# ScalarE empties two PSUM banks with one instruction of 1024 columns in the conv-and-inverse stage

## The chip, the core and the metric

The kernel runs on one core of one Trainium2 chip. The metric is the time of one execution on the device in microseconds (us); lower is better. A profile is taken from one further execution.

## What is computed

The reference is a small model in three parts. The first is a Fourier neural operator of four layers on 32 images of 64 x 64 points with 32 channels. In each layer

```
x1 = irfft2(mixing of the 12 x 12 low modes of rfft2(v))
x2 = einsum("bcxy,cd->bdxy", v, w_w[i]) + w_b[i]
v  = x1 + x2
v  = (v - mean) * rsqrt(var + eps) * g + b      # batch norm, then relu but for the last layer
```

Its output rows, with a text of 128 rows for each image, go through a linear attention and then a mixture of eight experts with a shared one. The change touches only the line v = x1 + x2: the inverse transform along y, the 32 x 32 channel product, the bias, and the eviction of the sum.

## The kernel before

The images lie in SBUF as `v`, 128 partitions (4 images x 32 channels) by 8 groups of 4096 positions, 32-bit. Every layer runs four stages one behind the other: the mixing of modes, the conv-and-inverse stage `phase_b`, a short chain of single-column instructions that turns the statistics into scale and shift, and (but for the last layer) the forward transform `phase_a`. The code is written out engine by engine, each engine executes its list in order, and semaphores tie the lists together; there is no scheduler. The loop over the first three layers runs on the chip, and the fourth layer is written out behind it.

`phase_b` works through 16 batches `bt`, each with four PSUM banks 0 to 3 (one for each of four groups i of images), 512 positions in a bank. In one batch TensorE issues, in this order (lines 694 to 705):

- `mixed(bt)` (line 670): for each row group r = 0 to 3 of 32 partitions, a wait on `oe_done`, then four products of 32 x 32 weights with 512 columns, one into each column group. Row group r writes bank r.
- `yinv(bt, i)` for i = 0 to 3 (line 681): six 16-bit matmuls of 256 columns that add the inverse transform into bank i; the last raises `fin_done`. Before the first of them it waits for `zl_done`, the split of this batch's transform input.
- between them `turn(bt + 1, 0)` and `turn(bt + 1, 1)` (line 659): four transposes each, which put the input of the next batch into banks 6 and 7.
- behind them, in the batches with c = bt % 4 = 0, 1, 2 of the first three quarters of the stage, 3, 3 and 2 calls of `xinv` (line 650): the inverse along x for the next quarter, six passes each, into banks 4 and 5 in turn. Even ones are evicted by ScalarE, odd ones by VectorE, both under the name `x_inverse` (lines 1048 and 1279), and the next `xinv` into the same bank waits for that eviction.

So of the 16 batches of a layer 9 are followed by `xinv` calls, 6 are followed directly by the next batch (c = 3 of the first three quarters and bt = 12, 13, 14), and bt = 15 is the last.

ScalarE copies the turned input to 16 bits (`zcopy`, line 1040, whose result VectorE's `z_low`, line 1272, completes) and evicts the four banks with the bias added (`evict`, line 1054, 128 x 512). VectorE reads every evicted piece for the statistics (`stats`, line 1285) and, behind its four `stats`, runs its share of `x_inverse`. Behind the last batch VectorE joins the statistics (line 1309), and the chain to scale and shift begins.

Of the kernel before, what the change touches and what calls it, by code (L numbers as in the profile page):

```python
# [5 lines left out]
ACT = mybir.ActivationFunctionType  # L6
# [9 lines left out]
NPOS = SX * SY  # L16
# [95 lines left out]
def build(nc, x, grid, xt, pint, pblk, txt, tables, fw, lp, qblk, qb, att, dxy, et, w1, w2, wr, b1, b2, pick, fold, rdram, out):  # L112
    ctx = ExitStack()
    with ctx:
        def sb(name, shape, dt=F32):
            return ctx.enter_context(nc.sbuf_tensor(name, shape, dt))

        def sem(name):
            return ctx.enter_context(nc.semaphore(name))

        v = sb("v", [128, G * NPOS])
# [29 lines left out]
        wblk, wb, gamma, beta = lps[:, 0:128], lps[:, 128:129], lps[:, 129:130], lps[:, 130:131]  # L152
# [60 lines left out]
        ps = ctx.enter_context(nc.psum_tensor("ps", [128, 8, 512], F32))  # L213
# [22 lines left out]
        fin_done, oe_done, bs_done = sem("fin_done"), sem("oe_done"), sem("bs_done")  # L236
# [68 lines left out]
        def batches():  # L305

            return [(4 * u + c, u, c) for u in range(4) for c in range(4)]

        def fills(u, c):

            a = sum(FILLS[:c])
            return [8 * (u + 1) + m for m in range(a, a + FILLS[c])] if u < 3 else []
# [18 lines left out]
        def settle(eng):  # L331

            eng.sem_inc(carried, 1)
# [196 lines left out]
        def _(pe):  # L530
# [112 lines left out]
            def phase_b(l):  # L643
                for r in range(4):
                    pe.wait_ge(v_stored[r], 16 * G * l + 16)
                pe.wait_ge(lp_loaded, 16 * (l + 1))
                pe.wait_ge(v_in, 128)
                pe.wait_ge(yt_done, 2 + (l + 1) * 6)

                def xinv(n):  # L650
                    u, i, kh = n // 8, (n % 8) // 2, n % 2
                    pe.wait_ge(i1e_done[n % 2], l * 16 + n // 2 + 1)
                    for j in range(3):
                        mm = pe.matmul(ps[:, IP[n % 2], 128 * j:128 * j + 128], Hs[:, 3 * kh + j, u // 2, i],  # L654
                                       ix[:, :].rearrange("p (a x) -> p a x", x=SX)[:, :, 32 * (u % 2):32 * (u % 2) + 32],
                                       start=True, stop=True)
                    mm.then_inc(i1_done, 1)

                def turn(bt, xg):
                    u, c, n = bt // 4, bt % 4, 2 * bt + xg  # L660
                    for half in range(2):
                        pe.wait_ge(i1e_done[half], 1 + l * 16 + 4 * (u + 1))
                    pe.wait_ge(zl_done, l * 32 + n + 1)
                    x0 = 8 * c + 4 * xg
                    for i in range(4):
                        mm = pe.transpose(ps[0:4 * KR, ZP[xg], 128 * i:128 * i + 128],  # L666
                                          I1o[u % 2][:, i, x0:x0 + 4].rearrange("p x k -> p (x k)"), ident[:, :])
                    mm.then_inc(t4_done, 1)

                def mixed(bt):  # L670

                    S_, o = bt // 8, 2048 * (bt // 4 % 2) + 512 * (bt % 4)
                    for r in range(4):
                        pe.wait_ge(oe_done, l * 64 + 4 * bt + r + 1)
                        settle(pe)
                        for j in range(4):
                            a = (4 * S_ + j) * NPOS + o
                            pe.matmul(ps[32 * j:32 * j + 32, r, :], wblk[32 * r:32 * r + 32, 32 * r:32 * r + 32],  # L678
                                      v[32 * r:32 * r + 32, a:a + 512], start=True, stop=False, skip_group_check=True)

                def yinv(bt, i):
                    pe.wait_ge(zl_done, 2 + l * 32 + 2 * bt + 2)
                    for xg in range(2):
                        zh, zl = (a[0:4 * KR, xg, i] for a in zbuf[bt % 2])
                        for z, table in ((zh, iy[0:4 * KR, 0:256]), (zh, iy[0:4 * KR, 256:512]), (zl, iy[0:4 * KR, 0:256])):
                            mm = pe.matmul(ps[:, i, 256 * xg:256 * xg + 256], z, table,  # L686
                                           start=False, stop=z is zl, skip_group_check=True)
                    mm.then_inc(fin_done, 1)

                for n in range(8):  # L690
                    xinv(n)
                turn(0, 0)
                turn(0, 1)
                for bt, u, c in batches():
                    mixed(bt)
                    yinv(bt, 0)
                    if bt < 15:
                        turn(bt + 1, 0)
                    yinv(bt, 1)
                    if bt < 15:  # L700
                        turn(bt + 1, 1)
                    yinv(bt, 2)
                    yinv(bt, 3)
                    for n in fills(u, c):
                        xinv(n)

                pe.wait_ge(dch, l * STEPS + 1)
                pe.matmul(ps[:, 0, 0:2], avg[:, :], agg, start=True, stop=True).then_inc(sm_done, 1)
                pe.wait_ge(dch, l * STEPS + 4)
                pe.matmul(ps[:, 1, 0:1], avg[:, :], sq, start=True, stop=True).then_inc(sm_done, 1)  # L710
# [207 lines left out]
            for k in range(NC):  # L918
                for p in range(E + 1):
                    n = k * 9 + p + 2  # L920
# [10 lines left out]
        def _(act):  # L931
            act.sem_inc(f2e_done, 2)
            act.sem_inc(x_last, 1)
            act.sem_inc(y_done, 4)
            act.sem_inc(oe_done, 4)
            act.sem_inc(h_done, 4)
            for sm_, n in ((wv_done, 4), (at_done, 6), (ve_done, 2), (gelu_done, 3)):
                act.sem_inc(sm_, n)
# [95 lines left out]
            def phase_b(l):  # L1034
                act.wait_ge(lp_loaded, 16 * (l + 1))

                def zcopy(bt, xg):
                    act.wait_ge(t4_done, 8 + l * 32 + 2 * bt + xg + 1)
                    act.wait_ge(fin_done, l * 64 + max(4 * bt, 4))
                    act.activation(zbuf[bt % 2][0][0:4 * KR, xg], ps[0:4 * KR, ZP[xg], :].rearrange("p (i n) -> p i n", i=4),  # L1040
                                   ACT.Copy).then_inc(zh_done, 1)

                def x_inverse(n):
                    u, i, kh = n // 8, (n % 8) // 2, n % 2
                    act.wait_ge(i1_done, l * 32 + n + 1)
                    if u >= 2:
                        act.wait_ge(t4_done, 8 + l * 32 + 8 * (u - 1))
                    act.activation(I1o[u % 2][:, i, :, 12 * kh:12 * kh + 12],
                                   ps[:, IP[0], 0:384].rearrange("p (k x) -> p x k", x=32), ACT.Copy).then_inc(i1e_done[0], 1)

                def evict(bt, i):
                    act.wait_ge(fin_done, 4 + l * 64 + 4 * bt + i + 1)
                    a = (4 * (bt // 8) + i) * NPOS + 2048 * (bt // 4 % 2) + 512 * (bt % 4)
                    act.activation(v[:, a:a + 512], ps[:, i, :], ACT.Identity, bias=wb).then_inc(oe_done, 1)  # L1054

                for n in range(0, 8, 2):
                    x_inverse(n)
                zcopy(0, 0)
                zcopy(0, 1)
                for bt, u, c in batches():  # L1060
                    evict(bt, 0)
                    if bt < 15:
                        zcopy(bt + 1, 0)
                    evict(bt, 1)
                    if bt < 15:
                        zcopy(bt + 1, 1)
                    evict(bt, 2)
                    evict(bt, 3)
                    for n in fills(u, c):
                        if n % 2 == 0:  # L1070
                            x_inverse(n)
                act.wait_ge(dch, l * STEPS + 5)
                act.activation(sd, var, ACT.Sqrt).then_inc(sq_done, 1)
                act.wait_ge(dch, (l + 1) * STEPS)
                act.wait_ge(oe_done, 4 + (l + 1) * 64)

            def step(l, last):
                mix(l)
                phase_b(l)
                if not last:  # L1080
                    phase_a(l)
# [110 lines left out]
        def _(dve):  # L1192
# [75 lines left out]
            def phase_b(l):  # L1268
# [11 lines left out]
                                    ps[:, IP[1], 0:384].rearrange("p (k x) -> p x k", x=32)).then_inc(i1e_done[1], 1)  # L1280

                def stats(bt, i):
                    dve.wait_ge(oe_done, 4 + l * 64 + 4 * bt + i + 1)
                    f, c = 4 * (bt // 8) + i, bt % 8
                    dve.bn_stats(st[:, (f * 8 + c) * 6:(f * 8 + c) * 6 + 6],  # L1285
                                 v[:, f * NPOS + c * 512:f * NPOS + c * 512 + 512]).then_inc(bs_done, 1)
# [356 lines left out]
```

## Time and profile before

| | |
|---|---|
| time before, median of 3 runs | 1813.81 us (1811.7 to 1815.52) |
| the profiled execution's own time | 1810.87 us |
| span of the profile, first to last instruction | 1808.9 us |
| TensorE matmul busy | 1320.3 us (73%) |
| VectorE busy | 975.0 us (54%) |
| ScalarE busy | 903.7 us (50%) |
| mean granted TensorE clock | 0.87 of full speed |

The busy times are sums over stages that differ; no engine is busy throughout. The span leaves 1.97 us of the execution's own time outside it. What sets the time of a stage is read from the order of its instructions and from what each waited for.

### The profile page before, as it was taken

The numbers are of one execution on the slowest core, as the hardware profiler recorded it, in microseconds if no ns is written. First come the engines' busy times: TensorE is split into PE (matmuls) and PEld (weight loads), VectorE is DVE, ScalarE is ACT, GpSimd is POOL, SyncE is SP. The second block draws the span as 40 slices with busy tenths as digits, with TensorE's granted clock in tenths as the row PEclk, the third lists the DMA queues.
The fourth block names the chain that finished last, engine by engine and source line by source line (L and its number), as shares of the span: only waits on it lengthen the run. The fifth ranks groups of instructions, "written<-read, shape, count | busy, mean of one in ns | idle before, by whom it ended". The sixth has DMA issues, their size and how long they took to land.

```text
span 1808.9 us, 35737 instructions
## 1 busy us (share of the span) xinstructions
PE 1320.3 (73%) x12910; PEld 858.7 (47%) x12910; DVE 975.0 (54%) x1437; ACT 903.7 (50%) x1521; POOL 117.6 (7%) x93
## 2 busy tenths in 40 slices
PE   5159976768977668987768989550795604999998
PEld 3157755657756556756557761110573402333332
DVE  4135556665556665656665662349315395545554
ACT  1135667765567765557765656320222311455553
POOL 2000000000000000000000001015201630000000
PEclk9669989979989979988989999885776855999999
DMA  4210034420024420005431011003000000000000
GB/s 80 58 47 2 2 119 171 159 80 1 2 86 163 172 90 19 2 15 208 161 104 40 2 24 29 14 33 135 0 0 1 0 0 1 1 1 1 18 0 18
DMA packets 56880, 93.10 MB, mean 51 GB/s; under 512 B 24546, under 2 KB 37426, under 8 KB 56242
## 3 DMA queue, kind: packets, MB, share of 16 engines
q1 hardware_dynamic: 42922, 40.96, 8.7%
q10 hardware_dynamic: 13824, 50.34, 7.1%
q8 instruction: 86, 1.41, 0.3%
q14 instruction: 48, 0.39, 0.1%
HBM read 32.49 MB, written 1.62 MB: 19 GB/s over the span
## 4 chain that ended last, share of the span: by engine, by line
PE 57%; DVE 16%; ACT 10%; issue 8%; another core or an unknown queue 3%; DMA 2%; POOL 1%; SPq 1%; ACTq 1%; DVEq 0%; POOLq 0%
PE ps L686 8%; PE ps L887 6%; PE ps L866 6%; PE ps L678 5%; PE ps L654 5%; PE ps L725 3%; ACT S L975 3%; ACT phase L959 3%; DVE S L1219 3%; PE ps L666 2%; PE ps L578 2%; PE ps L779 2%; PE ps L639 2%; DVE st L1285 2%
## 5 line engine op out<-in xcount | busy, mean ns | idle before, releaser
L1054 ACT ACTIVATE v<-ps,lps 128x512 f32<-128x512 f32 x256 | 173.7, 687 | 150.6 <-PE ps L686 150.6
L1182 ACT ACTIVATE v<-ps,XB 128x512 f32<-128x512 f32 x216 | 136.6, 684 | 133.0 <-PE ps L866 133.0
L1219 DVE TENSOR_TENSOR S<-ps,S 128x512 f16<-128x512 f32 x192 | 131.9, 687 | 110.5 <-ACT S L975 110.1
L1506 DVE TENSOR_TENSOR v<-v,ps 128x1024 f32<-128x1024 f32 x96 | 117.2, 1221 | 127.5 <-PE ps L875 127.4
L1285 DVE BATCH_NORM_STATS2 st<-v 128x6 f32<-128x512 f32 x256 | 163.3, 677 | 5.6 <-ACT v L1054 5.6
L589 PE MATMUL ps<-fy,S 128*128 128x48 f16 x768 | 84.8, 190 | 91.2 <-DVE S L1219 87.8
L639 PE MATMUL ps<-W,XB 128*64 128x64 f32 x1152 | 80.7, 249 | 90.9 <-ACT W L1020 78.0
L578 PE MATMUL ps<-ident,phase 128*128 128x128 f32 x768 | 133.1, 302 | 14.5 <-ACT phase L959 12.4
L975 ACT ACTIVATE S<-ps 128x512 f16<-128x512 f32 x192 | 113.6, 592 | 40.9 <-PE ps L578 39.8
L589 PEld LDWEIGHTS ps<-fy,S 128*128 128x128 f16 x768 | 63.9, 98 | 132.1 <-DVE S L1219 131.4
L654 PE MATMUL ps<-ix,phase 128*128 128x128 f32 x768 | 104.6, 289 | 27.6 <-DVE phase L1266 12.8
L959 ACT ACTIVATE phase<-v,sm 128x1024 f32 (+1 forms) x96 | 118.4, 1237 | 9.6 <-DVE sm L1325 6.8
L639 PEld LDWEIGHTS ps<-W,XB 128*64 128x64 f32 x1152 | 78.1, 162 | 94.9 <-issue 84.6
L887 PE MATMUL ps<-v,XB 128*64 128x512 f32 x432 | 116.5, 618 | 0.3 <-DVE v L1506 0.3
L866 PE MATMUL ps<-v 128*128 128x512 f16 x432 | 113.3, 385 | 3.6 <-ACT v L1182 2.5
L654 PEld LDWEIGHTS ps<-ix,phase 128*128 128x128 f32 x768 | 96.4, 199 | 32.9 <-issue 13.3
L678 PE MATMUL ps<-v,lps 32*32 32x512 f32 x2048 | 108.2, 598 | 0.0
L578 PEld LDWEIGHTS ps<-ident,phase 128*128 128x128 f32 x768 | 93.7, 153 | 15.9 <-issue 15.6
L686 PE MATMUL ps<-iy,S 96*128 96x256 f16 x768 | 100.0, 273 | 0.9 <-DVE S L1272 0.9
L686 PE MATMUL ps<-iy,Xr 96*128 96x256 f16 x768 | 98.7, 273 | 0.0
L686 PEld LDWEIGHTS ps<-iy,S 96*128 96x128 f16 x768 | 72.3, 97 | 35.5 <-issue 23.5
L686 PEld LDWEIGHTS ps<-iy,Xr 96*128 96x128 f16 x768 | 72.3, 98 | 34.4 <-issue 26.8
(237 smaller groups left out, 2519.4 us busy)
## 6 DMA issues: line engine op xcount, KB each, us to landing
v<-phase ACTq DMA_DIRECT2D x96, 512.0 KB, 3.1
W<-in_fw SPq DMA_DIRECT2D x48, 384.0 KB, 3.9
v<-norms SPq DMA_DIRECT2D x2, 3072.0 KB, 14.7
Xr<-Yr SPq DMA_DIRECT2D x336, 18.0 KB, 2.1
W<-in_w SPq DMA_DIRECT2D x2, 576.0 KB
Xr<-in_txt SPq DMA_DIRECT2D x2, 512.0 KB, 5.4
out<-Xr SPq DMA_DIRECT2D x4, 256.0 KB, 3.6
XB<-in_w SPq DMA_DIRECT2D x1, 576.0 KB, 3.6
```

The source lines that it names most:

```text
L578: mm = pe.transpose(ps[:, TP[c % 2], 128 * j:128 * j + 128], R[:, 512 * c + 128 * j:512 * c + 128 * j + 128], ident[:, :])
L639: mm = pe.matmul(ps[64 * par:64 * par + 64, (p % 2) * 2 + h, 64 * m:64 * m + 64], XB[:, par, 6 * h + m], W[:, ky % 4, 6 * h + m], start=Tr ...
L654: mm = pe.matmul(ps[:, IP[n % 2], 128 * j:128 * j + 128], Hs[:, 3 * kh + j, u // 2, i], ix[:, :].rearrange("p (a x) -> p a x", x=SX)[:, :, ...
L678: pe.matmul(ps[32 * j:32 * j + 32, r, :], wblk[32 * r:32 * r + 32, 32 * r:32 * r + 32], v[32 * r:32 * r + 32, a:a + 512], start=True, stop ...
L686: mm = pe.matmul(ps[:, i, 256 * xg:256 * xg + 256], z, table, start=False, stop=z is zl, skip_group_check=True)
L866: mm = pe.matmul(ps[:, n % 3, :], w[:, 256 * e + 128 * fh:256 * e + 128 * fh + 128], v[:, k * 256:k * 256 + 256].bitcast(F16), start=w is ...
L887: mm = pe.matmul(ps[64 * fh:64 * fh + 64, 5 + k % 2, :], W2v[:, fh, e], hid[:, n % SLOTS, 512 * fh:512 * fh + 512], start=p == 0, stop=p == E)
L959: act.activation(R[:, r * 1024:(r + 1) * 1024], v[:, bass.ds(g * NPOS + r * 1024, 1024)], ACT.Relu, bias=shift, scale=scale).then_inc(relu ...
L975: act.activation(Sh[:, c % 2], ps[:, TP[c % 2], :], ACT.Copy).then_inc(sh_split, 1)
L1054: act.activation(v[:, a:a + 512], ps[:, i, :], ACT.Identity, bias=wb).then_inc(oe_done, 1)
L1219: dve.tensor_tensor(Sl[:, c % 2], ps[:, TP[c % 2], :], Sh[:, c % 2], ALU.subtract).then_inc(sl_split, 1)
L1285: dve.bn_stats(st[:, (f * 8 + c) * 6:(f * 8 + c) * 6 + 6], v[:, f * NPOS + c * 512:f * NPOS + c * 512 + 512]).then_inc(bs_done, 1)
```

## The change

One `evict` call takes a pair of banks (0 and 1, or 2 and 3) with one instruction of 2 x 512 columns, so a batch has two evictions in place of four. A pair waits for the `yinv` of its second bank. Each eviction still raises `oe_done` by one, so the semaphore counts 32 in a layer in place of 64, and the waits of `mixed` (row groups 0 and 1 for the first pair, 2 and 3 for the second) and of `stats` (two pieces for a pair) are recounted. On ScalarE the order within a batch changes from evict 0, zcopy 0, evict 1, zcopy 1, evict 2, evict 3 to zcopy 0, pair 0, zcopy 1, pair 1.

```diff
@@ mixed (TensorE)
-                        pe.wait_ge(oe_done, l * 64 + 4 * bt + r + 1)
+                        pe.wait_ge(oe_done, l * 32 + 2 * bt + r // 2 + 1)
@@ start of ScalarE's list
-            act.sem_inc(oe_done, 4)
+            act.sem_inc(oe_done, 2)
@@ phase_b (ScalarE)
-                def evict(bt, i):
-                    act.wait_ge(fin_done, 4 + l * 64 + 4 * bt + i + 1)
-                    a = (4 * (bt // 8) + i) * NPOS + 2048 * (bt // 4 % 2) + 512 * (bt % 4)
-                    act.activation(v[:, a:a + 512], ps[:, i, :], ACT.Identity, bias=wb).then_inc(oe_done, 1)
+                def evict(bt, pair):
+                    act.wait_ge(fin_done, 4 + l * 64 + 4 * bt + 2 * pair + 2)
+                    f, a = 4 * (bt // 8) + 2 * pair, 2048 * (bt // 4 % 2) + 512 * (bt % 4)
+                    act.activation(v[:, f * NPOS:(f + 2) * NPOS].rearrange("p (f n) -> p f n", f=2)[:, :, a:a + 512],
+                                   ps[:, 2 * pair:2 * pair + 2, :], ACT.Identity, bias=wb).then_inc(oe_done, 1)
                 for bt, u, c in batches():
+                    if bt < 15:
+                        zcopy(bt + 1, 0)
                     evict(bt, 0)
                     if bt < 15:
-                        zcopy(bt + 1, 0)
+                        zcopy(bt + 1, 1)
                     evict(bt, 1)
-                    if bt < 15:
-                        zcopy(bt + 1, 1)
-                    evict(bt, 2)
-                    evict(bt, 3)
-                act.wait_ge(oe_done, 4 + (l + 1) * 64)
+                act.wait_ge(oe_done, 2 + (l + 1) * 32)
@@ stats (VectorE)
-                    dve.wait_ge(oe_done, 4 + l * 64 + 4 * bt + i + 1)
+                    dve.wait_ge(oe_done, 2 + l * 32 + 2 * bt + i // 2 + 1)
```

## Rows read from the trace of the kernel before

**Rows 1.** Busy time by stretch: conv-and-inverse stage of layer 0; forward transform behind it.

```profile
core 0: us, PE busy (x) PEld busy (x) DVE busy (x) ACT busy (x) POOL busy (x), PEclk, DMA share, GB/s
138.83:241.68 102.85, 98.46 (x1122) 73.89 (x1120) 62.66 (x105) 61.44 (x106) 0.00 (x0) 1.00 0.01 2
250.00:352.00 102.00, 72.57 (x1185) 59.13 (x1186) 62.07 (x102) 79.94 (x117) 0.00 (x0) 0.93 0.51 187
```

**Rows 2.** Chain that ended last, same layer, one batch's products: start us, us, what.

```profile
225.23 1.93 PE ps L678 x32
```

**Rows 3.** Timeline of a batch that no xinv follows: start us, us, engine, line.

```profile
221.55 0.55 PEld L686 LDWEIGHTS ps<-iy,S 96*128 96x128 f16 x6 [0.84 <-issue]
...
222.42 0.69 ACT L1054 ACTIVATE v<-ps,lps 128x512 f32<-128x512 f32 x1 [2.00 <-PE ps L686]
...
222.66 0.82 PE L686 MATMUL ps<-iy,S 96*128 96x256 f16 x6
223.00 0.58 ACT L1040 ACTIVATE Xr<-ps 96x512 f16<-96x512 f32 x1
...
223.51 0.69 ACT L1054 ACTIVATE v<-ps,lps 128x512 f32<-128x512 f32 x1
...
223.75 1.48 PE L686 MATMUL ps<-iy,S 96*128 96x256 f16 x12
...
224.61 1.34 ACT L1054 ACTIVATE v<-ps,lps 128x512 f32<-128x512 f32 x2
```

**Rows 4.** Weight loads at the end of that batch: row group 3, then the next yinv.

```profile
226.07 0.18 PEld L678 LDWEIGHTS ps<-v,lps 32*32 32x32 f32 x8 [0.47 <-issue]
227.09 0.22 PEld L686 LDWEIGHTS ps<-iy,Xr 96*128 96x128 f16 x3 [0.84 <-issue]
```

**Rows 5.** Weight loads of row groups 2 and 3 in a batch behind two xinv.

```profile
159.00 0.18 PEld L678 LDWEIGHTS ps<-v,lps 32*32 32x32 f32 x8
...
159.24 0.18 PEld L678 LDWEIGHTS ps<-v,lps 32*32 32x32 f32 x8
```

**Rows 6.** ScalarE's instructions by line and shape: count, busy us, mean ns of one.

```profile
L1054 ACT ACTIVATE v<-ps,lps 128x512 f32<-128x512 f32 x256 | 173.7, 687 | 150.6 <-PE ps L686 150.6
...
L959 ACT ACTIVATE phase<-v,sm 128x1024 f32 x72 | 89.1, 1238 | 0.7
...
L1048 ACT ACTIVATE Xr<-ps 128x384 f32<-128x384 f32 x32 | 15.7, 491 | 13.4 <-PE ps L654 13.4
...
L952 ACT ACTIVATE Xr<-ps 128x512 f32<-128x512 f32 x9 | 5.4, 598 | 22.6 <-PE ps L564 22.6
```

**Rows 7.** Timeline of a batch followed by three xinv, an even one first.

```profile
165.80 0.55 PEld L686 LDWEIGHTS ps<-iy,S 96*128 96x128 f16 x6 [0.84 <-issue]
...
170.19 0.49 ACT L1048 ACTIVATE W<-ps 128x384 f32<-128x384 f32 x1
...
170.73 0.74 PEld L654 LDWEIGHTS ps<-ix,phase 128*128 128x128 f32 x6
```

**Rows 8.** Timeline of the batch behind it, three xinv, an odd one first.

```profile
173.05 0.55 PEld L686 LDWEIGHTS ps<-iy,Xr 96*128 96x128 f16 x6 [0.84 <-issue]
...
175.73 0.68 DVE L1285 BATCH_NORM_STATS2 st<-v 128x6 f32<-128x512 f32 x1
...
178.71 0.54 DVE L1279 COPY W<-ps 128x384 f32<-128x384 f32 x1
179.29 0.74 PEld L654 LDWEIGHTS ps<-ix,phase 128*128 128x128 f32 x6 [1.42 <-DVE W L1279]
```

**Rows 9.** Timeline of the third batch of that quarter, followed by two xinv.

```profile
181.61 0.55 PEld L686 LDWEIGHTS ps<-iy,S 96*128 96x128 f16 x6 [0.84 <-issue]
...
186.56 0.37 PEld L678 LDWEIGHTS ps<-v,lps 32*32 32x32 f32 x24
```

**Rows 10.** Timeline of the last batch of the stage and the joining of statistics.

```profile
238.17 2.79 PE L686 MATMUL ps<-iy,Xr 96*128 96x256 f16 x24
239.03 2.65 ACT L1054 ACTIVATE v<-ps,lps 128x512 f32<-128x512 f32 x4 [2.00 <-PE ps L686]
...
242.56 1.89 DVE L1309 BATCH_NORM_AGGREGATE sm<-st 128x2 f32<-128x384 f32 x1
```

## The prediction, made before the changed kernel was run

> **What bounds the kernel now.** I read the busy time by stretch first, to see whether any engine is full in the stage that changes. In the stage's execution for layer 0 TensorE is busy for 98.46 of 102.85 us at a granted clock of 1.00, ScalarE for 61.44 and VectorE for 62.66 [rows 1]. So ScalarE has spare time on average, and what counts is where in a batch it is late. The chain of waits names only TensorE here, but it gives the 32 products of one batch 1.93 us [rows 2], and a wait can sit inside such a group. The timeline of a batch shows it. Let time 0 be the first weight load of `yinv(bt, 0)`, 221.55. Bank 0 is evicted from 0.87. `yinv(bt, 1)` ends at 1.93 (222.66 + 0.82) and the eviction of bank 1 starts at 1.96; `yinv(bt, 3)` ends at 3.68 (223.75 + 1.48), and the last eviction starts at 3.71, one length before the end of the two at 4.40 (224.61 + 1.34) [rows 3]. The evictions thus follow TensorE bank by bank, 0.03 us behind. Row group 3 of the next batch then loads its weights at 4.52, after 0.47 us in which the load path stood idle, and `yinv` of the next batch begins 1.02 later, at 5.54 [rows 4]. That 0.47 is TensorE waiting for the eviction of bank 3. The circle is: `yinv` 3 done, eviction of bank 3, row group 3, next `yinv`. Only the last of the four evictions lies on it; the other three run under TensorE's own work. The reader should see that a change that makes ScalarE do less, but finish bank 3 later, lengthens this circle.
>
> **What a pair costs.** No instruction of before reads 1024 columns from PSUM, so it is bounded. A 512-column eviction takes 687 ns; copies from PSUM to 32-bit take 491 ns for 384 columns and 598 for 512, 107 for 128 columns or 428 for 512 more [rows 6]. That makes 687 + 428 = 1115 ns. It takes the 89 ns by which the eviction exceeds the plain copy (687 - 598) as a charge per instruction, for its per-partition bias. If the bias cost nothing in the wide form, it would be 598 + 428 = 1026: the lower end. If a second bank had to be started anew, it would be 2 x 687 = 1374: the upper end. The only instruction of 1024 columns takes 1238 [rows 6], but it reads SBUF and has two per-partition operands, scale and bias. I take 1115, since the source, the function and the bias are those of the row it starts from.
>
> The Trainium skill, "ScalarE: Activation LUTs", section "What ACT_TABLE_LOAD costs", gives 280 + 0.833 N ns for an instruction with one pointer bias, the pointer as a fixed charge. For 1024 columns that estimate is 1133 ns, and the sum below would be 0.9 us larger (52 places by 0.018).
>
> **The change part by part.** *A batch followed directly by the next (6 in a layer, 24 in all).* Pair 0 may start when bank 1 is done, at 1.96; the copy that now stands ahead of it is no hindrance, because it stood behind the eviction of bank 0 before, began at 223.00, and still let the next eviction start at 223.51 [rows 3]. Pair 0 ends at 1.96 + 1.115 = 3.08. An instruction behind an eviction starts 0.10 before its recorded end (223.00 against 222.42 + 0.69), and one behind a copy 0.07 before its end [rows 3]; so the second copy runs from 2.98 and pair 1 could start at 3.49. Bank 3 is not done before 3.68, so pair 1 starts at 3.71, exactly where the last eviction starts now, and ends at 4.83 where that one ends at 4.40: 0.43 later. Next, row group 2 has to wait as well, because its bank is in the same pair. In before, row group 3 loads 0.12 after the end of its eviction (4.52 against 4.40). Now row group 2 loads at 4.95, and row group 3 behind it: where nothing is awaited, 3 loads 0.24 behind 2 (159.24 against 159.00 [rows 5]). So it loads at 5.19 and the next `yinv` starts at 6.21, against 5.54. That is 0.67 a batch, 24 x 0.67 = 16.1 us. The 0.24 is bounded by 0 (both loaded at once) from below; I know of no row that makes it larger.
>
> *The first batch of a quarter, three `xinv` with an even one first (3 in a layer, 12 in all).* The third `xinv` writes the bank that ScalarE's `x_inverse` empties, and that stands behind pair 1 on ScalarE. It now runs from 170.19 to 170.68 and the third `xinv` loads at 170.73 [rows 7], so there is no cover: TensorE is already waiting. Pair 1 starts at 165.80 + 3.71 = 169.51 and ends at 170.63; `x_inverse` starts 0.10 before, at 170.53, 0.34 later. 12 x 0.34 = 4.1 us.
>
> *The second batch, an odd one first (12).* Here the third `xinv` waits for VectorE's `x_inverse`, which stands behind four `stats`: it loads at 179.29, at the end of the copy from 178.71, with 1.42 us of idle loads ahead of it [rows 8]. VectorE's first `stats` of this batch starts at 175.73, 2.68 after 173.05, and runs with the rest without a pause to 178.71, five operations in 2.98. With pairs that first `stats` waits for pair 0: 3.08 + 0.03 = 3.11, 0.43 later. The third needs pair 1, done at 4.83, and its turn comes at 3.11 + 3 x 0.60 = 4.91, so it adds nothing. 12 x 0.43 = 5.2 us.
>
> *The third batch (12).* It is covered. Pair 1 ends at 181.61 + 4.83 = 186.44; the products of the next batch start at 186.56 behind the two `xinv` [rows 9], and row group 2 comes after 0 and 1. Cost 0.
>
> *The last batch of a stage (4).* Four `yinv` in a row take 2.79, and the last eviction ends at 3.51 (239.03 + 2.65 - 238.17) [rows 10]. Pair 1 starts at 2.82 and ends at 3.94. VectorE joins the statistics at 4.39, 0.88 behind the last eviction [rows 10]; now two pieces come free together, so one more `stats` of 0.60 stands behind it: 3.94 + 0.60 + 0.88 = 5.42. 1.03 each, 4.1 us. All that follows in a layer hangs on this chain, so it is late by as much.
>
> No DMA, queue or buffer moves: the loads of the next layer wait for the end of the chain as before. The recounted semaphores cost nothing; there are as many waits as before on TensorE and VectorE, and fewer on ScalarE.
>
> **Sum.** 16.1 + 4.1 + 5.2 + 4.1 = 29.5 us. The profiled execution took 1810.87 us, so it becomes 1840.4. The median of the runs shown is 2.94 higher, at 1813.81, and the forecast for it is 1843.3, rounded to 1843. The pair's price enters at 24 + 12 + 12 + 4 = 52 places, so each 0.1 us of it is 5.2 us.
>
> **The rivals.** (a) *ScalarE sets the pace, and the kernel gets faster.* Two evictions occupy 2 x (687 - 100) = 1174 ns, a pair 1015: 159 ns saved, 128 pairs, 20.4 us, which would give 1793. It decides if the evictions begin when the instruction before them ends, and not when a bank is done. For it: the eviction of bank 1 also starts 0.07 before the end of the copy ahead of it. Against it: each batch opens with 2.00 us of idle ScalarE, and the last eviction, the one that counts, starts 0.03 behind its bank [rows 3]. The Trainium skill speaks for this rival: "Advanced Engine Details and Errata", section "The Read-Write Bubble", advises tiles of 512 or 1024 elements and says that one instruction can read several banks. It speaks against it too: "Perfetto Trace Analysis", section "Optimizing Scalar/DVE Operations", says that grouping helps when the engine is saturated, and that breaking up can finish work sooner where it only makes others wait; rows 1 and 4 put this stage in the second case.
>
> (b) *Hidden anyway: no change.* It holds if pair 1 could end near 4.40, or if `yinv` waited for something later still, such as the split on VectorE. The idle 0.47 [rows 4] speaks against the second; the first would need a pair in 0.69 us. Time within 3.6 us of 1813.8.
>
> (c) *A pair costs as much as two.* 52 x 0.259 = 13.5 us more: 1857.
>
> (d) *TensorE's clock falls.* In this stage the granted clock is 1.00 throughout; in the forward transform, where TensorE idles more (72.57 of 102 us busy), the mean is 0.93, between the levels of 2.4 and 1.2 GHz [rows 1], and the change lets TensorE idle more here too. At 0.965, half that far, its 98.46 us would take 98.46 x (1/0.965 - 1) = 3.6 us longer in each layer: 14 us, 1858; at 0.93 7.4 us, 30 us, 1873.
>
> **How the numbers follow.** The forecast, with the pair between 1.03 and 1.24, has 0.71; its own range is 1833 (1843.3 - 52 x 0.089 - 24 x 0.24) to 1850 (52 x 0.123 = 6.4 more, for the 1238 ns row). (c) has 0.12, (d) 0.06, (a) 0.06, (b) 0.05. The range from 1831 to 1858 takes in the forecast and (c), and leaves out (a), (b) and most of (d), under 2 in 10. About 0.2%, 3.6 us, is what a measurement of this kernel can tell from no change. Faster is (a), 0.06; same is (b), 0.05; slower is the rest, 0.89.
>
> **What the profile of the changed kernel would show.** 128 evictions of 128x1024 with a mean near 1.12 us; batches without `xinv` 6.2 us apart where they are 5.54 now; row groups 2 and 3 loaded 0.1 and 0.35 behind the end of pair 1, with about 1.1 us of idle loads ahead; VectorE's first `stats` 3.1 behind `yinv`'s first load; the joining of statistics 5.4 behind the last batch's first `yinv`; the stage 7.4 us longer in each layer and no other stage changed. The prediction is wrong if pair 1 starts later than 0.03 behind bank 3, if the clock in the stage is below 1.00, or if a batch without `xinv` keeps its 5.54.

## The result, and the profile after

The changed kernel takes 1839.53 us (median of 4 runs, 1838.71 to 1839.89) against 1812.76 us (median of 4 runs of the kernel before beside it): 26.8 us slower, ratio 1.0148 with a 95% interval from 1.0132 to 1.0164. The forecast was 1843 with a range from 1831 to 1858 and slower as the likely side. Its profiled execution has a span of 1837.8 us where before had 1808.9.

The busy time by line (count, busy us, mean ns of one, idle time ahead of it) gives the price of a pair, which answers to [rows 6]:

```profile
L1054 ACT ACTIVATE v<-ps,lps 128x1024 f32<-128x1024 f32 x128 | 142.5, 1113 | 25.4 <-PE ps L686 21.5
```

A pair takes 1113 ns. ScalarE spends 142.5 us on evictions where it was 173.7, and the kernel is slower all the same. The timeline of a batch that no xinv follows answers to [rows 3]:

```profile
189.78 0.55 PEld L686 LDWEIGHTS ps<-iy,Xr 96*128 96x128 f16 x6 [0.84 <-issue]
...
191.12 0.59 ACT L1040 ACTIVATE S<-ps 96x512 f16<-96x512 f32 x1 [2.34 <-PE ps L666]
...
191.77 1.11 ACT L1054 ACTIVATE v<-ps,lps 128x1024 f32<-128x1024 f32 x1
...
192.01 1.48 PE L686 MATMUL ps<-iy,Xr 96*128 96x256 f16 x12
192.78 0.58 ACT L1040 ACTIVATE S<-ps 96x512 f16<-96x512 f32 x1
...
193.52 1.11 ACT L1054 ACTIVATE v<-ps,lps 128x1024 f32<-128x1024 f32 x1 [0.16 <-PE ps L686]
...
194.75 0.33 PEld L678 LDWEIGHTS ps<-v,lps 32*32 32x32 f32 x16 [1.16 <-issue]
...
195.92 0.55 PEld L686 LDWEIGHTS ps<-iy,S 96*128 96x128 f16 x6 [0.84 <-issue]
```

The last two yinv end at 192.01 + 1.48 = 193.49. Pair 1 starts 0.03 later, as the eviction of bank 3 did, and ends at 194.63. Row groups 2 and 3 load in one run of 0.33 us from 194.75, behind 1.16 us without a weight load (it was 0.47, [rows 4]). As one group's loads take 0.18 [rows 4], group 3 is 0.15 behind group 2 here and not the 0.24 of the prediction, and the next yinv starts 6.14 after this one. In the rows of the four layers these batches are 6.11 to 6.14 us apart (one takes 6.21), where all were 5.54; the forecast was 6.21.

The batch with three xinv, an even one first, answers to [rows 7]:

```profile
165.71 0.55 PEld L686 LDWEIGHTS ps<-iy,S 96*128 96x128 f16 x6 [0.84 <-issue]
...
170.44 0.48 ACT L1048 ACTIVATE W<-ps 128x384 f32<-128x384 f32 x1
170.97 0.74 PEld L654 LDWEIGHTS ps<-ix,phase 128*128 128x128 f32 x6 [0.43 <-ACT W L1048]
...
171.84 0.44 PEld L678 LDWEIGHTS ps<-v,lps 32*32 32x32 f32 x32
...
173.11 0.55 PEld L686 LDWEIGHTS ps<-iy,Xr 96*128 96x128 f16 x6 [0.84 <-issue]
```

The third xinv loads 5.26 after the first yinv, 0.33 later than before (4.93), behind ScalarE as forecast. But from the first load of the products to the next yinv it takes 173.11 - 171.84 = 1.27, and the 32 loads take 0.44. TensorE won some 0.18 here that the prediction did not have: in the kernel before, the products behind an odd batch, with nothing awaited, began their loads at 180.16, took 0.62 for them, and the next yinv loaded at 181.61 [rows 9], 1.45 later.

```profile
180.16 0.62 PEld L678 LDWEIGHTS ps<-v,lps 32*32 32x32 f32 x32
```

(This line is of the kernel before, the weight loads of that batch.) An undisturbed batch with the odd xinv first answers to [rows 8]:

```profile
203.32 0.55 PEld L686 LDWEIGHTS ps<-iy,Xr 96*128 96x128 f16 x6 [0.84 <-issue]
...
206.43 0.69 DVE L1284 BATCH_NORM_STATS2 st<-v 128x6 f32<-128x512 f32 x1 [0.49 <-ACT v L1054]
...
210.00 0.74 PEld L654 LDWEIGHTS ps<-ix,phase 128*128 128x128 f32 x6 [1.86 <-DVE Xr L1278]
...
210.87 0.43 PEld L678 LDWEIGHTS ps<-v,lps 32*32 32x32 f32 x32
...
212.14 0.55 PEld L686 LDWEIGHTS ps<-iy,S 96*128 96x128 f16 x6 [0.84 <-issue]
```

The first stats stands at 3.11, the third xinv loads 6.68 after the first yinv (6.24 before), and TensorE goes 1.86 us without a load where it was 1.42. The end of the stage answers to [rows 10]:

```profile
242.84 2.79 PE L686 MATMUL ps<-iy,Xr 96*128 96x256 f16 x24
244.36 1.11 ACT L1054 ACTIVATE v<-ps,lps 128x1024 f32<-128x1024 f32 x1 [2.81 <-PE ps L686]
...
245.67 1.11 ACT L1054 ACTIVATE v<-ps,lps 128x1024 f32<-128x1024 f32 x1 [0.20 <-PE ps L686]
...
248.25 1.89 DVE L1308 BATCH_NORM_AGGREGATE sm<-st 128x2 f32<-128x384 f32 x1
```

The statistics are joined 5.41 after the first of the last yinv, where it was 4.39. Last, the busy time by stretch (PE, PEld, DVE, ACT and POOL busy, then the granted TensorE clock) of the stage in layer 0, and of 3.9 us within it, behind an odd batch:

```profile
138.00:245.90 107.90, 100.22 (x1122) 73.06 (x1120) 62.47 (x103) 56.04 (x74) 0.00 (x0) 0.98 0.01 2
...
180.66:184.56 3.90, 3.90 (x42) 1.91 (x42) 0.56 (x1) 0.00 (x0) 0.00 (x0) 0.56 0.01 4
```

The granted clock, 1.00 throughout this stage before [rows 1], falls to nearly its lower level of 1.2 GHz for about 3.4 us right behind such a wait. This batch and the next take 9.60 + 7.07 us where their undisturbed likes take 8.82 + 6.22: 1.6 us. It happens once in layer 0 and once in layer 2.

### The profile page after: what moved, and what is told of

Same layout as the page of the kernel before. It is cut to its first block, busy times and chain, and to the rows that moved or that the text cites. A ratio compares the mean times of both kernels' runs of the same rounds, so it can differ in the third digit from the quotient of the medians.

```text
span 1837.8 us, 35135 instructions
## 1 busy us (share of the span) xinstructions
PE 1327.5 (72%) x12910; PEld 855.9 (47%) x12910; DVE 981.1 (53%) x1437; ACT 885.3 (48%) x1393; POOL 117.3 (6%) x93
## 4 chain that ended last, share of the span: by engine, by line
PE 55%; DVE 17%; ACT 12%; issue 8%; another core or an unknown queue 3%; DMA 2%; POOL 1%; SPq 1%; ACTq 1%; DVEq 0%; POOLq 0%
PE ps L686 8%; PE ps L887 6%; PE ps L866 6%; PE ps L678 4%; PE ps L654 4%; PE ps L725 3%; ACT S L975 3%; PE ps L666 3%; DVE S L1218 3%; ACT v L1054 3%; ACT phase L959 3%; PE ps L578 2%; PE ps L639 2%; PE ps L779 2%
## 5 line engine op out<-in xcount | busy, mean ns | idle before, releaser
L1054 ACT ACTIVATE v<-ps,lps 128x1024 f32<-128x1024 f32 x128 | 142.5, 1113 | 25.4 <-PE ps L686 21.5
L654 PE MATMUL ps<-ix,phase 128*128 128x128 f32 x768 | 109.3, 296 | 36.4 <-DVE phase L1265 13.4
L1040 ACT ACTIVATE Xr<-ps 96x512 f16<-96x512 f32 x64 | 37.5, 587 | 108.7 <-PE ps L666 108.7
```

What stands on the lines that cost most here:

```text
L1054: act.activation(v[:, f * NPOS:(f + 2) * NPOS].rearrange("p (f n) -> p f n", f=2)[:, :, a:a + 512], ps[:, 2 * pair:2 * pair + 2, :], ACT.I ...
```

## The experiments

Ten runs, nine variants and the changed kernel once more, were compared with runs of the kernel before on the same chip, whose medians were 1812.03 us for the first four, 1813.21 for the next four and 1815.16 for the last two. Periods are from one first yinv to the next, and a stage is counted from its first yinv to the joining of statistics. "Undisturbed" means that the granted clock was 1.00 in the batch.

**Each pair alone.** Banks 0 and 1 as a pair and 2 and 3 singly, or the other way round; a pair raises the count by two, so that TensorE's list is that of the kernel before. (The code is shortened: the conditions for the last batch are left out.)

```
                     zcopy(bt + 1, 0); evict_pair(bt, 0)      # first run, ScalarE's order
                     zcopy(bt + 1, 1); evict(bt, 2); evict(bt, 3)
...
                     evict(bt, 0); zcopy(bt + 1, 0)           # second run
                     evict(bt, 1); zcopy(bt + 1, 1); evict_pair(bt, 1)
```

> The kernel before, with banks 0 and 1 evicted by one instruction and banks 2 and 3 by one each (order on ScalarE: copy 0, pair 0, copy 1, evict 2, evict 3); all waits and counts of TensorE as before. Theory: what counts is when ScalarE ends bank 3, whichever instruction makes it late. Pair 0 ends at 3.08 after the first yinv load, copy 1 follows at 2.98, evict 2 at 3.49, evict 3 at 4.08 and ends at 4.76, where it ends at 4.40 in the kernel before. So a batch without xinv goes from 5.54 to 5.90 (24 x 0.36 = 8.7 us), the batch with an even xinv first loses 0.36 (12: 4.3), the one with an odd xinv first 0.43 through VectorE's first stats (12: 5.2), the end of a stage 0.28 (4: 1.1): 19 us slower in all. Rival, only the last bank's own eviction matters and pair 0 lies under TensorE's work: batches without xinv stay at 5.54, and only the 5.2 us by way of VectorE are lost.

Measured: 1843.59 us, ratio 1.0165 (1.0143 to 1.0187). The timeline of a batch without xinv, banks 0 and 1 as a pair:

```profile
228.08 0.55 PEld L686 LDWEIGHTS ps<-iy,Xr 96*128 96x128 f16 x6 [0.84 <-issue]
...
230.11 1.11 ACT L1059 ACTIVATE v<-ps,lps 128x1024 f32<-128x1024 f32 x1
...
231.12 0.58 ACT L1040 ACTIVATE S<-ps 96x512 f16<-96x512 f32 x1
...
231.59 1.25 ACT L1054 ACTIVATE v<-ps,lps 128x512 f32<-128x512 f32 x2
...
232.96 0.18 PEld L678 LDWEIGHTS ps<-v,lps 32*32 32x32 f32 x8 [0.39 <-issue]
...
233.98 0.55 PEld L686 LDWEIGHTS ps<-iy,S 96*128 96x128 f16 x6 [0.84 <-issue]
```

The pair itself awaits nothing late, yet everything behind it on ScalarE moves: bank 3 is out at 232.84, 4.76 after the first yinv, exactly the expected value, and the batch takes 5.90. So a pair that lies under TensorE's work is not free either. The stage of the undisturbed fourth layer is 108.1 us from its first yinv to the joining of statistics (102.6 before), 5.5 us, or 22 for four layers; the expectation's 19 was near, but the end of a stage lost 0.96 (5.36 against 4.40) where it had 0.28: VectorE's first stats of the last batch waits for the pair and starts 2.73 after the first yinv, against 1.58 before. The profiled execution (1848.71 us) has 12 us more in the stages, and that is the clock: four odd batches were followed by 6.8 us near the lower level, and took 9.7 to 9.9 us in place of 9.07, the ones behind them 8.8 to 9.0 in place of 6.4 to 6.6.

> The kernel before, with banks 2 and 3 evicted by one instruction and banks 0 and 1 by one each; counts as before, so row group 2 waits for the pair as row group 3 does. Theory: a batch without xinv as with both pairs and with the kernel before's waits, 5.54 to 6.21 (16.1 us); even xinv first 0.34 (4.1); odd xinv first 0.40, now because the third stats waits for the pair (4.87 against 4.47), 4.8; end of a stage 1.03 (4.1): 29 us slower, as much as both pairs would cost with these waits. Rival, the two pairs cost their share each and add up: then this run and the one with pair 0 alone should sum to the cost of both, some 27 us, and this one be near 15 to 20.

Measured: 1848.74 us, ratio 1.0200 (1.0176 to 1.0223). Batches without xinv 6.27, even first 7.64, odd first 9.04, the end 5.48. The undisturbed second layer takes 112.7 us (104.7 before): 32 us for four, and three odd batches with the lower clock behind them. The two runs sum to 68 us. Both pairs with the same wait values (the next run) cost 46.9, and without the lower clock the sum is 22 + 32 where both cost 32: the pair of banks 2 and 3 alone costs what two cost, and the rival that adds shares falls.

**The pairs with the old wait values.** Both pairs, each raising the count by two, so that TensorE (shown) and VectorE wait with the values of the kernel before:

```
-                        pe.wait_ge(oe_done, l * 32 + 2 * bt + r // 2 + 1)
+                        pe.wait_ge(oe_done, l * 64 + 4 * bt + r + 1)
```

> The changed kernel, but each pair raises the count of evictions by two and TensorE and VectorE wait with the four separate values of the kernel before (row groups 0 and 1 still wait for the same pair). TensorE's list is then the same, instruction by instruction, as in the kernel before. Theory: the changed kernel saved register arithmetic on TensorE that the prediction left out, since its new wait values are ones that the list computes anyway; with the old values row group 3 loads 0.24 behind 2 again and the products of a batch behind xinv take 1.46 to the next yinv in place of 1.27. In the first three layers 27 batches behind xinv lose about 0.2 and 18 others 0.09: 7 us slower than the changed kernel, some 1846, and the prediction's own periods appear (6.2; 7.6; 9.0; 6.5). In the fourth layer, where the values are constants, nothing changes. Rival, the arithmetic is hidden under the matmuls: 1839.5 as the changed kernel.

Measured: 1858.95 us (1849.11 to 1859.96), ratio 1.0237 (1.0201 to 1.0273). The weight loads of an undisturbed odd batch:

```profile
145.37 0.55 PEld L686 LDWEIGHTS ps<-iy,Xr 96*128 96x128 f16 x6 [0.84 <-issue]
...
152.12 0.74 PEld L654 LDWEIGHTS ps<-ix,phase 128*128 128x128 f32 x6 [1.92 <-DVE Xr L1278]
152.99 0.62 PEld L678 LDWEIGHTS ps<-v,lps 32*32 32x32 f32 x32
154.44 0.55 PEld L686 LDWEIGHTS ps<-iy,S 96*128 96x128 f16 x6 [0.84 <-issue]
```

The products take 1.45 again, their loads 0.62, and the undisturbed periods are 7.64, 9.07, 6.4 to 6.5 and 6.27, near the prediction's own 7.59, 8.99, 6.49 and 6.21. An undisturbed stage of layers 0 to 2 would be the sum of these and the end, 112.7 us, against 109.5 in the changed kernel. So register arithmetic on TensorE is the missing term. It shows in the profile of the kernel before as register instructions of line 674, the wait in `mixed` (instructions, then shortest, median and longest ns):

```profile
L674 PEldq ALU_OP  x189: 32/32/32, 135.7 to 797.9; - x189
L674 PEldq FUSED_REGOPS  x3: 37/37/37, 135.5 to 696.8; - x3
```

Those are 64 in each of the first three layers, one for each wait, and none in the fourth. The changed kernel has none at this line, and this variant has all 192 again. But the variant differs from the changed kernel in one thing more. On ScalarE the wait of each pair has become an instruction of its own (line 1052), which the changed kernel doesn't have:

```profile
L1052 ACTq EVENT_SEMAPHORE  x128: 17/17/17, 139.7 to 1125.9; - x128
```

With it a pair starts some 0.06 us later behind its bank: in the fourth layer's batches without xinv the two pairs start 2.03 and 3.78 after the first yinv, against 1.97 and 3.72 in the changed kernel. This is why the fourth layer, where the expectation had no change and TensorE does no arithmetic for these waits in either kernel, is 0.95 us longer (110.47 against 109.52). Of the 3.2 us between 112.7 and 109.5 some 2.2 are thus left for the arithmetic, 6.7 in three layers, where 7 were expected.

The likely reason that the changed kernel needs no such instructions, read from the code and not tried by itself, is that l * 32 + 2 * bt + 1 and + 2 are values that the waits on the split need anyway (line 663). The rest of the time above the expected 1846 is the clock again: three odd batches of the profile with 6.8 us near the lower level behind them, some 3.1 us each (9.94 + 8.71 against 9.07 + 6.49).

**The changed kernel again**, unaltered.

> The changed kernel once more, unaltered, on the same chip as the three others: 1839.5, and a second profile that shows whether the batches of 10.45 us and the lower granted clock at the head of the stage (one batch each in layers 0 and 2 of the first profile) come back in the same places. If they are part of the change, they come back; if they are accidents of one execution, they lie elsewhere or are gone.

Measured: 1839.05 us, ratio 1.0148 (1.0126 to 1.0171). The undisturbed periods come back to within 0.1 us; the lower clock inside the stage is found behind one odd batch, in layer 2, and not in layer 0. It belongs to odd batches, but which of them it strikes changes from execution to execution.

**Fewer waits with single evictions.**

```
+                    behind = bt == 0 or fills((bt - 1) // 4, (bt - 1) % 4)
                    for r in range(4):
-                        pe.wait_ge(oe_done, l * 64 + 4 * bt + r + 1)
-                        settle(pe)
+                        if behind:
+                            count = 4 if r == 0 else 0
+                        else:
+                            count = (2, 0, 3, 4)[r]
+                        if count:
+                            pe.wait_ge(oe_done, l * 64 + 4 * bt + count)
+                            settle(pe)
```

> The kernel before with its four single evictions, but TensorE waits less: behind xinv calls one wait for bank 3 ahead of all four row groups, elsewhere one for bank 1 ahead of row groups 0 and 1, then one each for banks 2 and 3. ScalarE and VectorE are untouched. Theory: the register arithmetic of the waits costs the products of a batch some 0.19 us in layers 0 to 2, and the changed kernel got it back by accident of its wait values. Then the batches behind xinv go from 7.25, 8.56 and 6.49 to 7.06, 8.38 and 6.25 in these layers, as they are in the fourth; 27 batches by 0.2 is 5 us faster, some 1807. Batches without xinv keep 5.54, since they wait for bank 3. Rival, the gain of the changed kernel came from its pairs and not from fewer register instructions: no change, 1812.

Measured: 1800.32 us, ratio 0.9935 (0.9919 to 0.9951), 13 us faster where 5 were expected. The loads of an odd batch:

```profile
176.54 0.74 PEld L654 LDWEIGHTS ps<-ix,phase 128*128 128x128 f32 x6 [1.41 <-DVE W L1285]
177.41 0.23 PEld L684 LDWEIGHTS ps<-v,lps 32*32 32x32 f32 x32
178.48 0.55 PEld L692 LDWEIGHTS ps<-iy,S 96*128 96x128 f16 x6 [0.84 <-issue]
```

The products now take 1.07 to the next yinv: 1.45 with four waits and their arithmetic, 1.27 with four waits and none, 1.07 with one wait. In the trace a wait and the increment of `settle` behind it are one instruction, under the helper's line 333; first the kernel before, then this one:

```profile
L333 PEldq EVENT_SEMAPHORE  x335: 51/51/35952, 39.0 to 1520.3; - x168
L333 PEldq EVENT_SEMAPHORE  x191: 51/51/35964, 39.0 to 1510.1; - x191
```

The edit takes out 144 of them, 36 a layer. Such an instruction, whose wait is long satisfied, costs TensorE's list some 0.07 us here even without arithmetic (0.20 for three), and the fourth layer, whose values are constants, gained as well (7.06 to 6.86). Batches without xinv kept 5.54, as expected. The direction was right and the size too small, since it counted the arithmetic alone.

**The second turn behind the fourth yinv.**

```
                    yinv(bt, 1)
-                    turn(bt + 1, 1)
                    yinv(bt, 2)
                    yinv(bt, 3)
+                    turn(bt + 1, 1)
```

(with its copy behind the four evictions and its split behind the third stats)

> The kernel before with four single evictions, but the second turn of the next batch stands behind the fourth yinv (TensorE), its copy behind the four evictions (ScalarE) and its split behind the third stats (VectorE). Theory, the circle from the end of the last yinv by the eviction of bank 3 to row group 3 sets a batch without xinv: yinv 3 ends 0.44 earlier, at 3.24, the last eviction at 3.96; now the split of the copied input is last, at about 5.15, so the batch takes about 5.2 in place of 5.54: 24 x 0.34 = 8 us faster, 1804. Batches with xinv stay as they are. Rival, TensorE's own instructions set the 5.54 and the 0.47 of idle loads only shifts: no change.

Measured: 1803.59 us, ratio 0.9954 (0.9939 to 0.9969), 10 us faster. A batch without xinv takes 5.21, and what is awaited last has changed hands:

```profile
219.75 0.55 PEld L686 LDWEIGHTS ps<-iy,S 96*128 96x128 f16 x6 [0.96 <-DVE S L1272]
...
221.71 2.00 ACT L1054 ACTIVATE v<-ps,lps 128x512 f32<-128x512 f32 x3
...
224.22 0.69 DVE L1272 TENSOR_TENSOR Xr<-ps,Xr 96x512 f16<-96x512 f32 x1
...
224.96 0.33 PEld L686 LDWEIGHTS ps<-iy,Xr 96*128 96x128 f16 x4 [0.96 <-DVE Xr L1272]
```

The last eviction ends at 223.71, 3.96 after the first yinv; the split ends at 224.91 and releases the next yinv. The circle of the prediction is the one that set 5.54.

**An earlier x_inverse on VectorE**, for the odd batch alone (and taken out of its old place behind the four stats), in the kernel before and in the changed one.

```
                    for i in range(1, 4):
                        stats(bt, i)
+                        if i == 1 and c == 1 and u < 3:
+                            x_inverse(8 * (u + 1) + 3)
```

> The kernel before; only VectorE's order changes: in the batch with an odd xinv first, its x_inverse stands behind the second stats and not behind the fourth. Theory: that batch is set by VectorE's lateness; x_inverse then starts at 4.5 after the first yinv load in place of 5.66, the third xinv loads at 5.06 in place of 6.24, and the batch takes 7.4 in place of 8.56: 12 x 1.18 = 14 us faster, 1798. Rival, bank 3's eviction or the xinv's own products are as late: under 3 us.

Measured: 1798.54 us, ratio 0.9931 (0.9910 to 0.9952), 14.7 us faster; odd batches 7.38 to 7.47 in the first three layers. The third xinv of one loads 5.05 after the first yinv, with 0.23 us without a load:

```profile
170.20 0.55 PEld L686 LDWEIGHTS ps<-iy,Xr 96*128 96x128 f16 x6 [0.84 <-issue]
...
175.25 0.74 PEld L654 LDWEIGHTS ps<-ix,phase 128*128 128x128 f32 x6 [0.23 <-DVE W L1279]
```

> The changed kernel with the same move on VectorE. Theory: the batch with an odd xinv first takes 7.6 in place of 8.82 (12 x 1.18 = 14 us), since what pairs cost there is a later first stats, which still counts, 0.26 as before. TensorE then stands idle for some 0.7 in that batch and not 1.86. If it is that idle time behind which the granted clock fell to 1.2 GHz in two of twelve such batches of the first profile of the changed kernel and in one of the second, the falls inside the stage go too, 2 us more: 1823. Rival, the falls come at their places whatever stands there: 1825, with batches of 1.6 us over the others still in the profile.

Measured: 1821.14 us (10 runs, 1814.76 to 1822.64), ratio 1.0038 (1.0025 to 1.0051), 18 us faster than the changed kernel. Odd batches take 7.64 in all four layers, with 0.68 us without a load, and no batch inside a stage is disturbed.:

```profile
177.99 0.74 PEld L654 LDWEIGHTS ps<-ix,phase 128*128 128x128 f32 x6 [0.68 <-DVE W L1278]
...
137.50:243.00 105.50, 99.44 (x1128) 73.33 (x1128) 63.98 (x107) 57.84 (x75) 0.00 (x0) 1.00 0.01 2
```

That is one profile with 12 odd batches, where the two of the changed kernel had 3 falls in 24, so by itself it doesn't show that the falls are gone.

**The moves together**, with single evictions.

> Four single evictions as in the kernel before, with the three edits together: fewer waits on TensorE, second turn behind the fourth yinv, x_inverse of the odd batch behind the second stats. Theory, the three act in different batches and add: 13 us by the waits, 9 by the late turn, 14 by the early x_inverse, 36 in all, 1777; periods 6.86, 7.0, 6.0 and 5.2. Rival, they overlap: with the late turn the split stands behind the x_inverse on VectorE, and the odd batch gains less, some 1785.

> The kernel before with fewer waits on TensorE and the early x_inverse, without the late turn. Theory, both add: 13 + 14 = 27 us, 1786; periods 6.86, 7.0, 6.0, 5.54.

Measured: all three 1776.23 us, ratio 0.9793 (0.9767 to 0.9818); without the late turn 1785.08, ratio 0.9830 (0.9804 to 0.9856). The gains add as expected. Periods of the first are 6.86, 6.93, 6.02 and 5.22 in every layer, and it beats both kernels: 39 us under the kernel before beside it, 63 under the changed one's run.

```profile
136.60:231.70 95.10, 93.22 (x1128) 72.09 (x1128) 63.78 (x107) 62.54 (x107) 0.00 (x0) 1.00 0.01 2
```

## Why the prediction was right

*What bounds the stage* held. Three experiments put the end of bank 3 later or earlier by other means, and the batches followed it: 5.90 with it at 4.76, 6.27 with a pair there, 5.21 with it at 3.96 (until the split took over). The expectations were 5.90, 6.21 and about 5.2.

*The price of a pair* was 1115 and is 1113 ns. The estimate of 1133 from the Trainium skill ("ScalarE: Activation LUTs", section "What ACT_TABLE_LOAD costs") is 20 ns over the measurement, and the measurement decides; its charge once per instruction for a pointer bias agrees with the trace, where the pair exceeds the plain copy's 1026 by 87 ns and the single eviction by 89.

*The terms*, from the rows of all layers of the first profile with undisturbed batches: without xinv 24 x 0.59 = 14.1 (forecast 16.1); even first 9 x 0.12 + 3 x 0.34 = 2.1 (4.1); odd first 9 x 0.25 + 3 x 0.44 = 3.6 (5.2); third batch 9 x -0.26 = -2.3 (0); end of the stage 4 x 1.02 = 4.1 (4.1). Together 21.6 us where 29.5 was forecast. In the fourth layer the three kinds with xinv are what was forecast, 0.34, 0.44 and 0.01. The mis-sized part is the step that said "The recounted semaphores cost nothing; there are as many waits as before on TensorE and VectorE": the waits are as many, but in layers 0 to 2 their values had cost TensorE some 0.2 us a batch in register arithmetic, and the recount spared it. The same arithmetic was in the 0.24 us by which row group 3 loads behind 2 "where nothing is awaited"; without it that is 0.15, which is the 0.09 missing in each batch without xinv. With the old values the terms come out as forecast, or a little over: 32 us undisturbed, of which the pair's separate wait on ScalarE has some 3.8.

So the total came nearer than the terms: they fell 7.9 us short, the clock and the head of the stages (next paragraph), which the sum had left out, gave most of that back, and that part of the near hit is luck.

*Rival (d)*, the clock, came true in part, and with it one of the prediction's own signs of being wrong, a clock below 1.00 in the stage. What it costs is a fall and not a lower mean: 1.6 us for each of the two odd batches of the first profile, one in the second. That makes 21.6 + 3.2 = 24.8 of the 28.9 us between the two spans. Of the rest 3.7 us lie in the head of the stage, from its first xinv to its first yinv (9.9 to 12.3 us a layer in both kernels). In the second profile of the changed kernel this head is only 1.4 us longer in sum than before, so that part isn't shown to belong to the change.

*Rivals (a), (b), (c)* fell. ScalarE's rate did not set the pace, a pair doesn't cost two, and nothing hid it. Of the Trainium skill's two rules the one for an engine that is not saturated ("Perfetto Trace Analysis", section "Optimizing Scalar/DVE Operations") agrees with this trace, where ScalarE is busy for 61.44 of 102.85 us [rows 1]; the one for large tiles ("Advanced Engine Details and Errata", section "The Read-Write Bubble") is borne out in ScalarE's busy time alone, 31.2 us less.

## What to carry to other kernels

Here merging evictions saved 31.2 us of ScalarE and lost 26.8 us, since ScalarE was not the bound; a case where it is the bound is not among these runs. Where a consumer waits for the last bank, the last eviction should be short and start as soon as its bank is done, and every instruction ahead of it on its engine counts as well. Read, for each kind of batch, which wait ends last, and move what stands in front of that one: two reorderings found in this way and fewer waits gave 39 us together. And count the waits and their register arithmetic on an engine that issues many small instructions, satisfied ones too: a change of the values alone moved this kernel by some 7 us.

## What the runs showed of the hardware that was not expected

A wait that is long satisfied is not free in TensorE's list: with one wait in place of four the products of a batch took 1.07 us to the next yinv in place of 1.27 without arithmetic, and 1.45 with it. On ScalarE a wait that became an instruction of its own made each pair start some 0.06 us later. Between the first yinv of a stage and its last eviction the granted clock was 1.00, but fell to near 1.2 GHz for 3.4 or 6.8 us, and only behind odd batches, in which TensorE had been without a weight load for 1.86 to 1.92 us: behind 3 of 24 in two profiles of the changed kernel and behind 10 of 36 in the three variants with pairs and the old wait values, and behind none of 12 in the kernel before (1.42 us) nor of 72 in the six variants with 0.17 to 1.45. All 13 were in the first three layers; behind the 15 odd batches of the fourth with the same wait there was none, so the wait alone doesn't decide it, and what the chip looks at isn't shown by these runs. The lower clock cost 1.4 to 3.3 us each time, so that a longer wait in one kind of batch can cost more than its own length.
